# Local attention in 32-token blocks on 32x32 tiles, pair mixing folded into Wo

### Which function is being tuned?

```python
def local_gqa_attn(x, wq, wk, wv, wo):      # H = 16, KVH = 4, HD = 8, WIN = 32
    q, k, v = split_heads(x @ wq, H), split_heads(x @ wk, KVH), split_heads(x @ wv, KVH)
    q, k = (rope(q, BASE_L), rope(k, BASE_L))
    q, k = (qk_norm(q), qk_norm(k))
    k, v = (repeat_kv(k), repeat_kv(v))
    i = jnp.arange(x.shape[1])
    diff = i[:, None] - i[None, :]
    mask = (diff >= 0) & (diff < WIN)
    return merge_heads(sdpa(q, k, v, mask)) @ wo
```

```python
    scores = jnp.where(mask[None, None], scores, jnp.finfo(scores.dtype).min)
    att = jax.nn.softmax(scores, axis=-1)
    y = jnp.einsum('bhqk,bhkd->bhqd', att, v_full)
    yp = y.reshape(bsz, H // 2, 2, seqlen, HD)
    y = jnp.einsum('bpitd,poi->bpotd', yp, pair_mix.astype(y.dtype)).reshape(bsz, H, seqlen, HD)
    out = y.transpose(0, 2, 1, 3).reshape(bsz, seqlen, dim) @ Wo.T
```

### What was edited?

Both local attentions call a new function, `attend_band`. A block of 32 keys meets the 64 queries that can see it, on tiles of 32x32, in two rounds of eight heads each. The maximum is taken for eight heads in one operation. Pair mixing is no longer done on the outputs: POOL multiplies two forms of Wo by the mixing weights and adds them, during an earlier expert stage.

```diff
@@ project_rope @@
...
+                               ACT.Identity, scale=rs[:, t, 0:1]).then_inc(values_taken, 1)
+    return {"values": ((values_taken, NT),), "first": ((taken_dve, 1), (taken_act, 1)), "pair": ((taken_dve, 2), (taken_act, 1)), "all": ((taken_dve, 3), (taken_act, 2))}
-    return {"first": ((taken_dve, 1), (taken_act, 1)), "all": ((taken_dve, 3), (taken_act, 2))}
...
@@ new function attend_band @@
+def attend_band(net, ready, with_max, scale, wo, dst=None, add=None):
+    w, PS = net.w, net.PS
+    CHUNK, SPAN, BLOCKS, ROUNDS = WINDOW, 2 * WINDOW, TOK // WINDOW, 2
+    PER_ROUND, QUADS = HG // ROUNDS, P // WINDOW
+    COLS = NT * SPAN
+    TURN, V_TURN, WO = (1, 2), (0, 3), (5, 6)
+    mask_q, mask_k = net.mask_bf["lmask_qk"], net.mask_bf["lmask_kq"]
+    ex = [net.big[:, 4 * n:4 * n + 4, 0:PER_ROUND * COLS] for n in range(ROUNDS)]
+    outT = net.tmps[:].rearrange("p a c -> p (a c)").rearrange("p (n i t r c) -> p n r i t c", n=ROUNDS, r=QUADS, i=PER_ROUND, t=NT)
+    y = PS[:, WO[0]:WO[0] + NT, 0:P]
+    def rows(j):
+        return slice(VW * j, VW * (j + 1))
+    def quad(b):
+        return slice(CHUNK * (b % QUADS), CHUNK * (b % QUADS + 1))
+    def scores_at(n, j):
+        return PS[:, 4 * n + j, 0:PER_ROUND * COLS].rearrange("p (i c) -> p i c", i=PER_ROUND)
+    def sums_at(n):
+        return PS[:, 4 * n:4 * n + QUADS, 0:PER_ROUND * NT * CHUNK].rearrange("p r (i t c) -> p r i t c", i=PER_ROUND, t=NT)
...
+        @block.tensor
+        def _(pe):
...
+            def add_mask(n, mask, heads=range(HG)):
+                for j in heads:
+                    pe.matmul(scores_at(n, j), net.ident_bf[:], bc(mask.unsqueeze(1), [P, PER_ROUND, COLS]), start=True, stop=False,
+                              skip_group_check=True)
+            def row_scores(n):
+                for i in range(PER_ROUND):
+                    for b in range(BLOCKS):
+                        first = max(b - 1, 0)
+                        at = i * COLS + b // QUADS * SPAN + (first - b + 1) * CHUNK
+                        n_keys = (b + 1 - first) * CHUNK
+                        for j in range(HG):
+                            ins = pe.matmul(PS[quad(b), 4 * n + j, at:at + n_keys], net.qT[rows(j), PER_ROUND * n + i, b * CHUNK:(b + 1) * CHUNK],
+                                            net.kT[rows(j), 0, first * CHUNK:first * CHUNK + n_keys], start=False, stop=True, skip_group_check=True)
+                ins.then_inc(row_scores_ready, 1)
+            def turn_max(n):
+                pe.wait_ge(max_ready, n + 1)
+                for i in range(PER_ROUND):
+                    for t in range(NT):
+                        at = (i * NT + t) * P
+                        ins = pe.transpose(PS[:, 4 * n, at:at + P], net.neg[n][:, i, t, :], w["ident"][:])
+                ins.then_inc(max_turned, 1)
+            def scores(n):
+                if with_max:
+                    add_mask(n, mask_k, range(1, HG))
+                    pe.wait_ge(max_added, n + 1)
+                    add_mask(n, mask_k, range(1))
+                for b in range(BLOCKS):
+                    count = min(SPAN, TOK - b * CHUNK)
+                    at = b // QUADS * SPAN
+                    for j in range(HG):
+                        ins = pe.matmul(scores_at(n, j)[quad(b), :, at:at + count], net.kT[rows(j), 0, b * CHUNK:(b + 1) * CHUNK],
+                                        net.qT[rows(j), PER_ROUND * n:PER_ROUND * (n + 1), b * CHUNK:b * CHUNK + count],
+                                        start=False, stop=True, skip_group_check=True)
+                ins.then_inc(scores_ready, 1)
+            def weigh(n, b, q):
+                for j in range(HG):
+                    at = (b // QUADS * HEADS + j) * (HD + 1)
+                    part = b // QUADS * SPAN + (q - b) * CHUNK
+                    rhs = ex[n][quad(b), j, :].rearrange("p (i c) -> p i c", i=PER_ROUND)[:, :, part:part + CHUNK]
+                    ins = pe.matmul(sums_at(n)[rows(j), q % QUADS, :, q // QUADS, :], net.vflat[quad(b), at:at + VW], rhs,
+                                    start=b == q < QUADS, stop=b < q or q == 0, skip_group_check=True)
+                return ins
+            def outputs(n):
+                pe.wait_ge(exp_ready, n + 1)
+                for b in range(BLOCKS):
+                    ins = weigh(n, b, b)
+                ins.then_inc(own_ready, 1)
+                pe.wait_ge(own_ready, n + 1)
+                for b in range(BLOCKS - 1):
+                    ins = weigh(n, b, b + 1)
+                ins.then_inc(out_ready, 1)
+            def turn_out(n, t):
+                pe.wait_ge(out_read, 1 if n == 0 else 2 + t)
+                for i in range(PER_ROUND):
+                    g = PER_ROUND * n + i
+                    ins = pe.transpose(PS[:, TURN[t], g * P:(g + 1) * P], net.tmps[:, g, t * P:(t + 1) * P], w["ident"][:])
+                return ins
...
+            when("values")
+            if with_max:
+                add_mask(0, mask_q)
+                when("pair")
+                row_scores(0)
+                when("all")
+                add_mask(1, mask_q)
+                row_scores(1)
+                turn_max(0)
+                scores(0)
+                turn_max(1)
+                scores(1)
+            else:
+                add_mask(0, mask_k)
+                when("pair")
+                scores(0)
+                when("all")
+                add_mask(1, mask_k)
+                scores(1)
+            outputs(0)
+            outputs(1)
+            for t in range(NT):
+                turn_out(0, t)
+            turn_out(1, 0).then_inc(turned, 1)
+            turn_out(1, 1).then_inc(turned, 1)
+            net.keep_warm(pe, WARM_OUT, bank=7)
+            for t in range(NT):
+                turn_heads(t)
+                project(t)
...
+        @block.scalar
+        def _(act):
+            for n in range(ROUNDS):
+                act.wait_ge(scores_ready, n + 1)
+                act.activation(ex[n], PS[:, 4 * n:4 * n + HG, 0:PER_ROUND * COLS], ACT.Exp, scale=scale).then_inc(exp_ready, 1)
+            load_table(net, act, ACT.Sqrt)
+            act.wait_ge(out_read, 2)
+            act.activation(outT[:, 1, :, :, 1, :], sums_at(1)[:, :, :, 1, :], ACT.Identity).then_inc(out_read, 1)
+            for t in range(NT):
+                act.wait_ge(v_turned, t + 1)
+                act.activation(net.RT[:, t * P:(t + 1) * P], PS[:, V_TURN[t], 0:P], ACT.Identity).then_inc(v_taken, 1)
+            net.ends["act"] = (v_taken, NT)
+        @block.vector
+        def _(dve):
+            def row_max(n):
+                dve.wait_ge(row_scores_ready, n + 1)
+                parts = PS[:, 4 * n:4 * n + HG, 0:PER_ROUND * COLS].rearrange("p j (a c) -> p j a c", c=SPAN)
+                out = net.neg[n].rearrange("p i t c -> p (i t) c")[:, :, HD::VW].rearrange("p a j -> p j a")
+                dve.tensor_reduce(out, parts, AX.X, ALU.max, negate=True).then_inc(max_ready, 1)
+            def add_max(n):
+                q = net.qT[:, PER_ROUND * n:PER_ROUND * (n + 1), :].rearrange("p g c -> p (g c)")
+                dve.wait_ge(max_turned, n + 1)
+                dve.tensor_tensor(q, q, PS[:, 4 * n, :], ALU.add).then_inc(max_added, 1)
...
+            if with_max:
+                for n in range(ROUNDS):
+                    row_max(n)
+                for n in range(ROUNDS):
+                    add_max(n)
+            dve.wait_ge(out_ready, 1)
+            dve.tensor_copy(outT[:, 0].rearrange("p r i t c -> p r (i t) c"), sums_at(0).rearrange("p r i t c -> p r (i t) c")).then_inc(out_read, 1)
+            dve.wait_ge(out_ready, 2)
+            dve.tensor_copy(outT[:, 1, :, :, 0, :], sums_at(1)[:, :, :, 0, :]).then_inc(out_read, 1)
+            for t in range(NT):
+                scale_heads(t)
+            for t in range(NT):
+                take_stats(t)
...
@@ callers, weights @@
-    attend(net, ready, True, False, HD ** -0.5, HG, w["l_wo"][:], net.Y, add=net.U)
+    attend_band(net, ready, False, HD ** -0.5, w["l_wo"][:], net.Y, add=net.U)
...
                 pool.tensor_copy(net.dnA_bf[:], w["L3f_dnA"])
                 pool.tensor_copy(net.dnB_bf[:], w["L3f_dnB"]).then_inc(halved, 1)
-                pool.wait_ge(halved, 1)
-                net.ends["pool"] = (halved, 1)
+                pool.wait_ge(net.landed["l2_mixer"], 16)
+                pool.tensor_scalar(w["L2a_wo"][:], w["L2a_wo"][:], w["L2a_mix"][:, 0:1], None, ALU.mult).then_inc(halved, 1)
+                pool.tensor_scalar(w["L2a_partner"][:], w["L2a_partner"][:], w["L2a_mix"][:, 1:2], None, ALU.mult).then_inc(halved, 1)
+                pool.wait_ge(halved, 3)
+                pool.tensor_tensor(w["L2a_wo"][:], w["L2a_wo"][:], w["L2a_partner"][:], ALU.add).then_inc(halved, 1)
+                net.ends["pool"] = (halved, 4)
...
-    out = attend(net, ready, True, True, HD ** -0.5, HG, w["L2a_wo"][:], mix=w["L2a_mix"])
```

(82 more changed lines are left out.)

### What did one profiled run look like?

One profiled execution on the slowest core, in us unless ns is written; L12 is line 12 of the kernel. 1 busy time (PEld: TensorE's weight loads), 2 busy tenths in 40 slices (PEclk: granted clock), 3 DMA queues, 4 the chain that ended last, 5 costly groups with the idle time before them and its releaser, 6 DMA issues.

```text
span 350.7 us, 7695 instructions; the slowest of 8 cores (345.3 to 350.7 us)
## 1 busy us (share of the span) xinstructions
PE 300.9 (86%) x3096; PEld 199.9 (57%) x3111; DVE 190.0 (54%) x580; ACT 151.4 (43%) x272; POOL 19.7 (6%) x38
## 2 busy tenths in 40 slices
PE   4778977998988988999889788998998899797883
PEld 1346854654646554999556365654446687673462
DVE  2645896436266545112574636646766695955233
ACT  3145452563541454645425382342336673332242
POOL 2001120000000003000000000000021000100300
PEclk9998996999999998999999999999999899999897
DMA  8999997000000000000000000000000000000000
GB/s 201 302 328 348 336 339 258 2 2 0 2 2 0 2 3 1 2 0 2 0 2 2 1 2 0 3 2 0 1 3 2 2 4 0 4 5 2 0 0 17
DMA packets 2307, 19.09 MB, mean 54 GB/s; under 512 B 224, under 2 KB 992, under 8 KB 1376
## 3 DMA queue, kind: packets, MB, share of 16 engines
q1 hardware_dynamic: 2272, 18.60, 16.2%
HBM read 18.46 MB, written 0.13 MB: 53 GB/s over the span
## 4 chain that ended last, share of the span: by engine, by line
PE 65%; DVE 22%; ACT 5%; issue 5%; DMA 1%; POOL 0%; DVEq 0%; ACTq 0%; SPq 0%
PE PS L323 10%; PE PS L1508 5%; PE PS L1529 4%; PE PS L1253 4%; PE PS L1219 3%; PE PS L1263 3%; PE PS L1231 2%; PE PS L1143 2%; PE PS L1874 2%; DVE turned L1367 2%; PE PS L1280 2%; PE PS L906 2%; DVE qk L1371 1%; PE PS L907 1%; PE PS L2296 1%
## 5 line engine op out<-in xcount | busy, mean ns | idle before, releaser
L323 PE MATMUL PS<-masks 128*128 128x512 bf16 x223 | 61.8, 409 | 14.5 <-DMA masks<-in_masks 5.0
L323 PEld LDWEIGHTS PS<-masks 128*128 128x128 bf16 x237 | 21.6, 104 | 46.3 <-issue 8.4
L1353 ACT ACTIVATE big<-PS 128x1536 f32<-128x1536 f32 (+4 forms) x25 | 26.7, 1091 | 33.4 <-PE PS L1253 33.4
L181 ACT ACT_TABLE_LOAD x31 | 39.8, 1283 | 1.4 <-PEq L2584 0.7
L1219 PE MATMUL PS<-masks 128*128 128x256 bf16 (+1 forms) x128 | 24.4, 285 | 3.1 <-DVE qk L1371 1.5
L1367 DVE TENSOR_REDUCE turned<-PS 128x4 f32<-128x512 f32 (+2 forms) x24 | 20.3, 887 | 10.1 <-PE PS L1231 10.1
L1219 PEld LDWEIGHTS PS<-masks 128*128 128x128 bf16 x128 | 11.1, 97 | 13.8 <-DVE qk L1371 5.5
L1563 ACT ACTIVATE big<-PS,w_l_attend 128x256 f32<-128x256 f32 x32 | 13.6, 477 | 10.5 <-PE PS L1529 10.5
L1253 PE MATMUL PS<-qk 32*128 32x128 f32 (+2 forms) x320 | 17.4, 331 | 0.0
L1529 PE MATMUL PS<-UT,w_l_up 128*128 128x256 f32 x64 | 15.4, 384 | 0.4 <-ACT big L1563 0.4
L1508 PEld LDWEIGHTS PS<-w_l_down,big 128*128 128x128 f32 x128 | 15.3, 192 | 0.3
(11 more groups left out here) (373 smaller groups left out, 547.5 us busy)
## 6 DMA issues: line engine op xcount, KB each, us to landing
w_l_up<-in_l_up SPq DMA_DIRECT2D x2, 2048.0 KB, 33.1
w_l_down<-in_l_down SPq DMA_DIRECT2D x2, 2048.0 KB, 38.2
w_l_experts<-in_l_experts SPq DMA_DIRECT2D x1, 3038.0 KB, 14.4
w_l<-in_l SPq DMA_DIRECT2D x1, 2993.5 KB, 53.6
w_l_attend<-in_l_attend SPq DMA_DIRECT2D x1, 1724.0 KB, 21.8
w_l_mixer<-in_l_mixer SPq DMA_DIRECT2D x1, 864.0 KB, 46.1
w_l_mixer<-in_l_mixer SPq DMA_DIRECT2D x1, 593.0 KB, 15.3
w_l_mixer<-in_l_mixer SPq DMA_DIRECT2D x1, 256.0 KB, 4.4
```

Of the source, the lines that this page charges most:

```text
L181: act.preload_act_table(func)
L323: pe.matmul(self.PS[:, bank, :], self.ident_bf[:], self.masks[:, 0:512].bitcast(BF16), start=True, stop=True)
L1353: act.activation(ex[g % 2][:, :, c0:c1], PS[:, base:base + 4, c0:c1], ACT.Exp, scale=scale).then_inc(exp_ready, 1)
```

### What were the times without the change?

| what | value |
|---|---|
| time, median of 3 | 354.05 us (353.31 to 354.19) |
| the profiled execution: its time | 352.56 us |
| its span, slowest core | 350.7 us |
| other cores' spans | 345.3 to 350.1 us |
| busy: PE, DVE, ACT, POOL | 300.9, 190.0, 151.4, 19.7 us |
| chain that ended last: PE, DVE, ACT, issue | 65%, 22%, 5%, 5% |
| granted TensorE clock in both local attentions | 1.00 |

### What was predicted before the run?

TensorE was taken to bound both local attentions, through the number and pace of its instructions. Savings of 0.6 us in the first and 1.8 in the second summed to 2.4 us, 351.7 us; forecast 351.8 us, range 348.0 to 356.5.

### Faster or slower?

Change in run time: +2.6%.

With the change the kernel takes 362.6 us (median; undisturbed runs 361.7 to 363.3) against 353.7 us: the ratio is 1.026, 95% interval 1.021 to 1.031 (the 353.7 us are the median of four runs, one more than the 354.05 us rest on). Forecast were 351.8 us. Some executions take some per cent longer, with a lower clock on a part of the cores; the undisturbed runs are the others.

The account below looks back on a forecast made before the run.

Parts of the forecast that it names:

- the sum for the outputs and row scores: Both attentions: outputs 120 instructions a round, 2.1 us; row scores about 128, 2.2 us a round, at 18 ns each.
- Taking the pair mixing off the path: Second attention: six VectorE operations of the pair mixing leave the path, giving most of the 1.8 us saved there.
- the second attention's 1.8 us: Projection to last Wo product: old 21.5 us, new 19.7 us, so 1.8 us saved.
- The reduction over 1,024 columns: Second attention, after masks and row scores: 1.3 us by estimate, as three over 512 columns took 2.05 us.
- POOL's operations: Three small operations on POOL run under the expert stage and cost nothing.
- The first attention's sum: Stretch to the turned heads: old about 9.1 us, new 8.5 us, so 0.6 us saved.
- The last copy, transposes and semaphores: End of the first attention: second round's copy 0.45 us, last transposes 0.3 us, semaphores 0.3 us.
- The strongest way to the other side: Both attentions: small tiles take 25 ns, not 18; roughly 870 instructions cost about 6 us more, 357 us; no separate chance.

### Why was the prediction wrong?

The forecast was a gain of 2.4 us, to 351.8 us; measured was a loss of 9 us, from 353.7 to 362.6.

**The main cause.** On 32x32 tiles TensorE uses up its instructions faster than the packets of about 16 KB bring them. It stood still for 6.1 us a core inside the two attentions, 1.9 us in the first and 4.3 in the second; every gap ended 1.2 to 1.6 us after an instruction packet had landed, and none was there before. The first attention took 18.0 us instead of 16.4, the second 26.5 instead of 25.6, where savings of 0.6 and 1.8 us were forecast. In both the clock fell to 1.2 GHz as well. Of the 9 us, 5.4 are on the median core and the rest is one core that stays at 1.2 GHz much longer, in a later stage.

**The step that failed** is the sum for the outputs and row scores, which multiplied the number of instructions with a pace read from bursts of 32 and 64 instructions. The pace was not too fast: scores ran at 14 ns an instruction and the outputs, their gap left out, at 17, with 18 assumed. But the new attentions run several hundred such instructions in a row, and over that length the supply counts, which no short burst shows. A gap belonged into the sum of the first attention and three into that of the second. With matmuls of full size put in three places of the first attention and five of the second, 5.2 us of work more, the gaps shrank from 6.1 to 2.0 us, both attentions got shorter, by 0.7 and 1.2 us, and the kernel took 357.9 us instead of 362.6. With the outputs in bf16, half their instructions, it took 352.7 us (undisturbed runs 349.3 to 353.9) with 2.6 us of gaps. Both runs bear out the gaps as a wait for instructions; neither says by itself what they cost in time, as the first also has a less delayed slowest core and the second less work.

**The clock** was left at 1.00 by the prediction, because both attentions had it before. After the change the eight transposes at the end of each attention took 1.90 us, against 1.44 where matmuls in the gaps had kept the clock up, the products with Wo 0.79 instead of 0.50, and the stage behind the second attention began at the low clock; the rest of the kernel behind it grew by 2.1 us in the median core. With the second attention left old this stretch was 102.6 us again. With the outputs in bf16 the clock still fell on every core, in the first attention after no gap longer than 0.9 us. And small tiles alone can do it: in the last attention of the kernel before, two of eight cores went from 1.00 to 0.50 after matmuls on tiles of 16x128 and 32x64 that had kept TensorE busy without a gap. In the changed attentions the shares of tiles and gaps were not separated.

**The slowest core** was not in the prediction at all. The time is that of the slowest of eight cores. After the change its distance from the median core is 6.6 us in the profiled run instead of 2.9, since that core ran 20.5 us of the last attention at 1.2 GHz. Twelve matmuls of full size added there, and nothing else, took the kernel from 362.6 to 358.4 us and that distance to 1.7 us in the profiled run, 2.7 to 4.0 in the others. The old kernel is not free of such cores: in 4 of 26 executions of it one or two cores had 357.7 to 358.7 us at a mean clock of 0.938 while the others stayed below 352, though no trace shows in which stage. After the change every undisturbed execution has one. Why an untouched stage loses its clock more often when an earlier stage changes stays open; from 280 us on no core of the changed kernel has a gap for instructions of 0.4 us or more.

**The terms that held.** Taking the pair mixing off the path was put at most of the second attention's 1.8 us; alone it shortened this attention by 1.7 us, and the kernel from 353.6 to 349.4 us (ratio 0.985 to 0.995). The 2.5 us beyond the 1.7 were not foreseen and are not explained. The reduction over 1,024 columns was put at 1.3 us and took 1.23. POOL's operations cost nothing.

**The first attention's sum**, 8.5 us for the new form against 9.1 for the old, was about right but for what it left out. On one core masks took 1.0 us, scores 1.8 (2.4 assumed) and outputs 4.1 without their gap (4.2). The last copy, transposes and semaphores were put at 1.05 us; all eight transposes wait behind the last outputs in TensorE's order, and they took 1.4 us at full clock. Together that is 8.3 us, by estimate. Measured were 10.5 us: 1.65 of the excess is the gap, the other 0.5 the low clock in the transposes.

**The strongest way to the other side**, small tiles at 25 ns and 357 us, named the right place and the wrong mechanism. As an average with its gaps included the outputs did come close: from 89.62 to 95.38 us for 240 instructions, 24 ns each. It put the loss at 6 us for roughly 870 instructions. By the code there are 992, 368 in the first attention and 624 in the second, so 7 ns more each would be 6.9 us. That the gaps measured 6.1 us is a coincidence of two different things, and the clock came on top.

The best of the runs is the kernel before with nothing but the pair mixing moved into Wo, 349.4 us. Against it the new attention costs 6.9 us in the first place alone (two runs), 7.9 in the second alone, and 13.2 in both.

### What carries over to other kernels?

Count instructions as well as array time when work is cut into small tiles: a pace read from a burst of 64 does not hold for several hundred, and gaps called "issue" in a run of matmuls, with an instruction packet landing before each ends, are the sign. Look at the granted clock of the stretch behind such work too, and at the distance of the slowest core from the median one. Where a change has two parts, time each alone; here one was worth 4 us by itself (interval 1.9 to 5.3) and hidden by the other.

### What did the runs show of the hardware?

TensorE ran 32x32 tiles with 128 moving columns at 14 ns an instruction (64 in 0.89 us). The Trainium skill, page "TensorE: Matmul & The Clock Gate", section "Wait — 56ns, not 53.3ns?", has about 25 ns from start to start as the least; this trace shows less for matmuls on different tiles, and the measurement decides. Wherever TensorE stood still for instructions in the two attentions, it went on 2.2 to 2.9 us after the start of a packet, in every kernel that had such gaps. With the new attention in the second place alone, a gap of 0.8 to 2.0 us opened on all eight cores some 30 us later, in a stage that no one had touched and that has none with the old attention there. The granted clock fell from 1.00 to 0.50 on matmuls of 16x128 and 32x64 tiles while TensorE was busy for all of 3.30 us.
